# Initial pass of a graph network: the scans' carried columns copied by ScalarE instead of VectorE

### Which function is being tuned?

```python
gate = jax.nn.silu(edge_attr @ F1W + F1b) @ F2W + F2b
ei = emb[atom_z[src]]
ej = emb[atom_z[dst]]
gate = gate + (ei * (ej @ adapt)).sum(-1, keepdims=True)
...
msg = gate * h[dst] * (cw * mj)[:, None]
agg = jax.ops.segment_sum(msg, src, num_segments=N)
tot = jnp.clip(jax.ops.segment_sum(mj, src, num_segments=N), 1e-08, None)
h = _ln(h + agg / tot[:, None], gn, bn)
```

### What was edited?

ScalarE writes column 0 of `v` and of `qi` straight from the last column of the other half's buffer (from `vc` and `qc` for the first tile), and the weights' row of `v` from `logm`. VectorE's four carry copies and its weights' copy go, and three of the five self-waits a tile. After the last tile ScalarE leaves the final carry in `vc`.

```diff
-                def turn(t):
-
+                def turn(t, back=True):
+
+                    act.wait_ge(flags_ready[t.b], t.m)
+                    act.wait_ge(v_done[t.h], t.n)
+                    act.wait_ge(so_ready[t.h], t.n)
+                    nc.scalar.sem_inc(hold, 1)
+                    nc.scalar.copy(v[t.h][:, H, 1:TC + 1], logm[:, bass.ds(t.k * TC, TC)])
+                    nc.scalar.copy(v[t.h][:, :, 0], v[1 - t.h][:, :, TC] if back else vc[:, :])
                     act.wait_ge(t2_ok[t.h], t.n)
-                    act.wait_ge(so_ready[t.h], t.n)
                     nc.scalar.copy(v[t.h][:, 0:H, 1:TC + 1],
                                    pf_all[:, t.h, :].rearrange("p (t f) -> p f t", f=H)).then_inc(v_in[t.h], 1)
...
-                def spread_q(t):
+                def spread_q(t, back=True):
...
                     act.wait_ge(sc_ok[t.h], t.n)
+                    nc.scalar.copy(qi[t.h][:, 0:GF, 0], qi[1 - t.h][:, 0:GF, TC] if back else qc[:, 0:GF])
                     nc.scalar.copy(qi[t.h][:, 0:GF, 1:TC + 1],
...
                 store(Tile(LOOPS, 1))
+                nc.scalar.copy(vc[:, :], v[1][:, :, TC])
...
                     dve.wait_ge(qi_ready[h], t.n + 1)
-                    c.link(nc.vector.tensor_copy(q_[:, 0:GF, 0], qc[:, 0:GF]))
                     dve.wait_ge(cq_ready, t.k + 1)
...
                     dve.wait_ge(q_done, t.k + 2)
-                    nc.vector.tensor_copy(qc[:, 0:GF], q_[:, 0:GF, TC])
...
                     dve.wait_ge(v_in[h], t.n)
-                    nc.vector.tensor_copy(v_[:, :, 0], vc[:, :])
-                    c.link(nc.vector.tensor_copy(v_[:, H, 1:TC + 1], logm[:, bass.ds(t.k * TC, TC)]))
                     dve.wait_ge(cv_ready[h], t.n)
...
-                    dve.wait_ge(v_done[h], t.n + 1)
-                    c.link(nc.vector.tensor_copy(vc[:, :], v_[:, :, TC]))
-
-                per = SIX * 5
+                per = SIX * 2
```

More of the change, by code:

```diff
@@ L1345, in store @@
                                   ).then_inc(so_sent[t.h], 16)
-                spread_q(Tile(0, 0))
+                spread_q(Tile(0, 0), back=False)
                 spread_q(Tile(0, 1))
                 spread_v(Tile(0, 0))
-                turn(Tile(0, 0))
+                turn(Tile(0, 0), back=False)
                 with act.Fori(0, LOOPS) as i:
@@ L1421, in _ @@
                 scores(c, Tile(0, 0))
-                c.last(4)
+                c.last(3)
                 with dve.Fori(0, LOOPS) as i:
-                    c = Chain(dve, chain, i * per + 4)
+                    c = Chain(dve, chain, i * per + 3)
                     for j in range(1, SIX + 1):
@@ L1431, in _ @@
                     c.last(per)
-                c = Chain(dve, chain, LOOPS * per + 4)
+                c = Chain(dve, chain, LOOPS * per + 3)
                 queries(c, Tile(LOOPS, 1))
```

### What does the profiler show before the change?

One profiled execution on the slowest core, in us unless ns is written; L12 is line 12 of the kernel. 1 busy time (PEld: TensorE's weight loads), 2 busy tenths in 40 slices (PEclk: granted clock), 3 DMA queues, 4 the chain that ended last, 5 costly groups with the idle time before them and its releaser, 6 DMA issues. The chain is left out here.

```text
span 14317.8 us, 86026 instructions
## 1 busy us (share of the span) xinstructions
PE 2443.0 (17%) x17725; PEld 1715.0 (12%) x17725; DVE 6909.2 (48%) x9975; ACT 4723.5 (33%) x5307; POOL 9963.4 (70%) x10181
## 2 busy tenths in 40 slices
PE   7688888401000001000001000001000000000000
PEld 3366666300000001000001000001000000000000
DVE  8677777797444445344444344444444444211112
ACT  7566666574222222222222222222222222111111
POOL 2277777545777776777776777776777776677776
PEclk9978887655555555555555555555555555555555
DMA  8033333585333332333332333332333333111111
GB/s 323 17 117 117 117 117 116 198 322 174 92 96 95 94 94 67 94 95 94 94 94 71 91 95 94 94 94 74 89 93 94 95 95 77 37 40 40 40 40 37
DMA packets 1412762, 1438.93 MB, mean 100 GB/s; under 512 B 1074228, under 2 KB 1158900, under 8 KB 1397988
## 3 DMA queue, kind: packets, MB, share of 16 engines
q1 hardware_dynamic: 1017094, 694.29, 17.8%
q0 software_dynamic: 347104, 503.20, 14.0%
q10 hardware_dynamic: 48510, 240.90, 4.1%
HBM read 925.19 MB, written 512.45 MB: 100 GB/s over the span
## 5 line engine op out<-in xcount | busy, mean ns | idle before, releaser
L1482 POOL DMA_INDIRECT arena<-node_rows,ea x6272 | 5988.2, 955 | 2035.3 <-issue 2001.3
L1569 DVE SCALAR_TENSOR_TENSOR arena<-ea,arena 128x1120 f32<-128x1120 f32 x224 | 299.1, 1335 | 3948.5 <-DMA arena<-node_rows,ea 3948.5
L901 POOL DMA_INDIRECT edge_rows_by_src<-rows_pl,pos_pl x1568 | 1531.5, 977 | 512.1 <-issue 470.2
L1482 POOL DMA_INDIRECT arena<-source_rows,pair_i x1568 | 1479.4, 944 | 545.2 <-issue 499.1
L1620 DVE TENSOR_TENSOR_SCAN v<-banks,v 128x1421 f32<-128x1421 f32 (+1 forms) x280 | 869.7, 3106 | 1450.7 <-ACT v L1504 1443.0
L1514 ACT ACTIVATE banks<-d 128x28 f32<-128x28 f32 x224 | 44.3, 198 | 4276.7 <-DVE d L1600 4276.7
L1716 PE MATMUL banks<-ident,vc 128*49 128x128 f32 x6 | 2.5, 421 | 8228.0 <-DVE diag L1732 8228.0
L1716 PEld LDWEIGHTS banks<-ident,vc 128*49 128x49 f32 x6 | 0.9, 157 | 8229.6 <-issue 8229.6
L1526 ACT COPY so<-v 128x1372 f32<-128x1372 f32 (+1 forms) x280 | 759.8, 2714 | 181.4 <-DVE v L1620 181.4
L1575 DVE TENSOR_TENSOR_SCAN banks<-banks,qi 128x1392 f32<-128x1392 f32 x224 | 686.6, 3065 | 7.7
L1504 ACT COPY v<-arena 128x1344 f32<-128x1344 f32 x56 | 137.4, 2454 | 1315.9 <-DMA arena<-source_rows,pair_i 1315.9
(11 more groups left out here) (352 smaller groups left out, 11564.7 us busy)
## 6 DMA issues: line engine op xcount, KB each, us to landing
state_rows<-so ACTq DMA_DIRECT2D x336, 700.0 KB, 3.3
arena<-fill_rows SPq DMA_DIRECT2D x280, 672.0 KB, 11.5
ea<-edge_rows_by_src SPq DMA_DIRECT2D x224, 574.0 KB, 5.4
arena<-node_rows,ea POOLq DMA_INDIRECT x6272
er<-edge_rows_by_src SPq DMA_DIRECT2D x37, 2408.0 KB, 9.9
dst_fill_rows<-zeros_cn SPq DMA_DIRECT2D x56, 1134.0 KB
new_d_pl<-dst_fill_rows SPq DMA_DIRECT2D x196, 324.0 KB
arena<-edge_rows_by_src SPq DMA_DIRECT2D x19, 2408.0 KB, 9.8
```

The source lines that it names most:

```text
L901: nc.gpsimd.indirect_dma_start(out=wide, out_offset=bass.IndirectOffsetOnAxis(ap=pos[q][:, j:j + 1], axis=0), in_=rows[q][:, j, :], in_off ...
L1482: nc.gpsimd.indirect_dma_start(out=out, out_offset=None, in_=src, in_offset=bass.IndirectOffsetOnAxis(ap=idx, axis=0)).then_inc(m["g_lande ...
L1569: nc.vector.scalar_tensor_tensor(gh[:, :, 0:RBF], ea[h][:, :, 0:RBF], 0.1, gh[:, :, 0:RBF], ALU.mult, ALU.add).then_inc(m["rows_used"][h], 1)
```

### How long did it take before?

| what | value |
|---|---|
| time, median of 3 | 14280.53 us (14279.48 to 14288.81) |
| profiled execution, its time / its span | 14319.69 us / 14317.8 us |
| initial pass, first to last carry copy (L1414) | 2754.1 to 3411.3 us, 56 tiles |
| v scan (L1411), query scan (L1390), mean of one in the pass | 3.119 us, 2.091 us |
| GpSimd multiply (L1293), add (L1297), mean of one | 2.44 us, 3.03 us |
| other VectorE copies of the change in the pass (L1408, L1388, L1393, L1409), mean of one | 0.202, 0.201, 0.190, 0.174 us |
| ScalarE's small operations elsewhere (128x28: L1514, L1525) | 0.198, 0.242 us |
| DMA share in the middle of the pass (2800 to 3300 us) | 0.85 to 0.87 |
| issue to landing in the pass: edge rows, fill rows, store | 9.9, 11.5, 10.6 us |

### What happened to the run time?

Change in run time: -0.65%.

| | before | after |
|---|---|---|
| median, 4 runs each | 14284.67 us (14279.48 to 14290.65) | 14192.19 us (14186.67 to 14198.93) |
| first to last v scan of the pass (55 steps) | 2750.9 to 3408.2 us: 657.3 | 2759.2 to 3320.2 us: 561.0 |
| a tile | 11.95 us | 10.20 us |

The ratio is 0.9935 with a 95% interval of 0.9918 to 0.9953: faster by 92 us. The spans of the two profiled executions lie 133 us apart. The v scans of the pass make 96.3 us of it; the first of them starts 8.3 us later after the change, and behind the last one there are 45 us more (10909.6 against 10864.6 us), in passes whose code is the same. The profiled execution of before was, at 14319.69 us, slower than each of its four timed runs. So the pass's 96.3 us are what the 92 us of the medians are explained by, and neither the start nor the tail is put down to the change.

A forecast was written before the change was run, and what follows sets the result against it. ScalarE was to bound the initial pass: 8.95 + 0.6 + 0.65 + 0.3, about 10.5 us a tile, taken as 10.8 for DMA. 1.15 us times 55 tiles, 63 us less, gave 14218 us, range 14188 to 14250.

The forecast's parts named there:

- VectorE loses about 2.9 us a tile: Initial pass: the v carry copy, the qc copy (0.13) and two copies before the v scan (0.2) leave VectorE, to some 9 us.
- ScalarE sets the pace: Initial pass: with VectorE cut to some 9 us a tile, ScalarE becomes the limit, at about 10.5 us a tile.
- ScalarE's sum of about 10.5 us a tile: Initial pass: 8.95 us of present work, 0.6 of remaining idle time, 0.65 of added copies, 0.3 of gaps.
- three small copies: Copies that ScalarE takes over in each tile of the initial pass: 0.20 to 0.24 us each, 0.65 us together.
- the wait for its own store: ScalarE's idle time after the store's copy, for its own semaphore and the store's issue: 0.6 us a tile, which stays.
- 10.8 us, since the DMA engines stand near the same bound: Initial pass: DMA transfers of 9.9 to 10.3 us a tile lie close to ScalarE's 10.5, so 10.8 us was taken.
- The way to a slower end, late loads that stall ScalarE: Initial pass: later loads under fuller DMA stall ScalarE to 12.6 us a tile, 36 us more, 14317 us; slower: chance 0.03.

### Why was the prediction right, and where its size was off?

The main cause: in the kernel before, VectorE's copy of 49 carried columns waited each tile for GpSimd's add to end, 2.324 us on average where the same copy took 0.20 us in the last tile, with GpSimd idle. The change takes every copy off VectorE between the scan that sums the messages (the v scan) and the query scan, so nothing waits there; a tile went from 11.95 to 10.20 us and the kernel from 14284.67 to 14192.19 us. That the form of the operation makes the wait, and not the amount of VectorE's work, is shown by leaving all on VectorE and moving the same columns with a one-input reduce: 0.242 us in the same place, and the kernel took 0.9947 of its time (0.9935 with the change). Written with two SBUF inputs, the same move took 2.368 us and the time did not change (1.0001).

- **VectorE loses about 2.9 us a tile, most of it the wait for GpSimd.** Right. VectorE was busy 622 of 645 us, 11.5 us a tile; after the change it is busy 473.50 of 555 us, 8.7 us a tile: 2.8 us less.
- **What the prediction did not say: that wait is passed on.** It summed the copies as if each took its price away with it. With the v carries alone moved, the query carry copy, next in line, grew from 0.201 to 2.529 us and the ratio was 0.9987; with only the query carries and the weights' row moved, the long copy stayed at 2.385 us and the ratio was 0.9989. The sum held only because the change removes both, a condition that the prediction did not state; to that extent it came right by luck.
- **Then ScalarE sets the pace.** Right as far as the waits show it; no run shortens ScalarE alone. Its wait for the v scan fell from 114.2 us to 3.8; it is busy 506.67 of 555 us and waits 42.3 for its own store.
- **ScalarE's sum of about 10.5 us a tile.** A little too high: 10.20 measured. The sum was 8.95 of old work, 0.65 for three small copies, 0.6 for the wait for its own store and 0.3 of gaps. The busy time is 9.31 us a tile (506.67 over 555 / 10.20 tiles), so the copies added 0.36 and not 0.65; the wait for its own store came to 0.78 (42.3 us over as many tiles), and the gaps to 0.11, which is all that is left of the tile. The price of the copies was off the most. They are recorded at 0.277, 0.250 and 0.216 us but overlap what follows: in one tile the next copy starts 0.12 us after the weights' copy starts, and 0.18 us after the carry copy of `v` starts.
- **10.8 us, since the DMA engines stand near the same bound.** Wrong, and with the term before it the reason why 62 us (off 14280.53) were forecast and 92 measured: the 0.3 us added for it are 16 us over 55 tiles. The prediction put the transfers of a tile at 9.9 to 10.3 us. The DMA share rose to 0.95, and to 0.98 in some stretches, which makes 9.7 to 10.0 us of a tile of 10.20, and ScalarE shows no wait for a load. VectorE shows 46 us of them, off the path: afterwards it waits another 30.9 us for ScalarE to copy the messages into `v`. Where VectorE set the pace, in the kernel with the one-input reduces, such waits made 0.63 us of a tile of 10.59; so the concern was real, but on the engine that no longer led.
- **The way to a slower end, late loads that stall ScalarE.** It did not come: ScalarE's waits outside its own store are 9 us around a stretch of 555, none of them for a load.

### What carries over to other kernels?

Here a short VectorE instruction that took ten times its like, and whose end fell together with the end of a GpSimd instruction, was waiting and not working. To test such a suspicion, look for the same instruction at a place where GpSimd is idle. Taking away the one that waits is not enough, since the next that needs the same thing inherits the wait; the whole stretch beside GpSimd's work has to be free of such operations, by moving them or by another form (a one-input reduce in place of a copy). And before an allowance is made for two bounds that lie close, ask which engine would wait at the second, and whether that engine still leads.

### What did the runs show of the hardware?

- The wait depends on the operation's form. Beside GpSimd's add, copies of 49 and 32 columns (2.324 and 2.529 us), a two-input maximum of 49 columns (2.368 us) and a copy of 28 columns that met the add's last 0.33 us (0.36 us) waited to its end. A one-input reduce of the same 49 columns (0.242 us), scans with their factors in PSUM (3.12 us beside GpSimd's work and with GpSimd idle), and a copy of one column (0.15 us, at 3000.08 us in the changed kernel, while the add ran to 3000.54) did not. The Trainium skill, page "VectorE: DVE Perf Modes", section "The perf-mode tier table", states that a copy of fp32 in SBUF has a faster mode and a reduce only the plain one; the reduce's 0.242 us beside the add agrees with the wait belonging to the faster mode or to a second SBUF input. No run here separates the mode from the operation, or shows why the copy of one column goes free.
- The time spent waiting is recorded as busy time of the waiting instruction, not as idle time before it. The copy of 49 columns stands at 125.5 us busy in 54 tiles of the kernel before, with 1.8 us idle ahead of it; VectorE's 96% there held 2.1 us a tile of waiting (2.324 less 0.20).
